# Mamba background turns placed anew, GpSimd's refinement and normalisation in single steps, dt times u on VectorE

## The edit

The tables of turns get new numbers. GpSimd's `normalise`, which did the five steps of the Newton refinement and four normalisations at one chunk, is split: `refine_rms` does one step at each of five chunks, `normalise(i, j)` one tile at each of four. `times_u` (delta times u) moves from GpSimd's list to VectorE's.

```diff
-        NORM = -76
-        XNT = [-70, -68]
-        XNT_OUT = [-65, -64]
-        IN = [(-63, -63), (-55, -55), (-51, -51), (-48, -47)]
-        TAP = [-58, -53, -49, -44]
-        CONV = [(-57, -56, -55), (-51, -49, -49), (-48, -48, -47), (-43, -42, -42)]
-        HALO = -60
-        SILU_CONV = -41
-        SILU_GATE = 79
-        XD = (-39, -39, -39, -38)
+        NEWTON = [-96, -91, -90, -88, -87]
+        NORM = [-80, -79, -76, -75]
+        XNT = [-66, -64]
+        XNT_OUT = [-63, -62]
+        IN = [(-60, -59), (-55, -55), (-53, -53), (-49, -48)]
+        TAP = [-57, -53, -51, -45]
+        CONV = [(-56, -56, -55), (-52, -51, -50), (-50, -49, -46), (-44, -43, -43)]
+        HALO = -59
+        SILU_CONV = -42
+        SILU_GATE = 78
+        XD = (-40, -39, -38, -38)
         XD_OUT = -37
-        BCT = -14
-        BCT_OUT = -13
-        Z = [-34, -31, -27, -19]
-        Z_OUT = [-33, -29, -25, -16]
-        SLOPE = [-32, -28, -23, -14]
-        LOGS = [-30, -25, -21, -13]
-        SERIES = [-31, -25, -16, -13]
-        REPLACE = [-29, -21, -15, -12]
-        FINISH = [-28, -20, -14, -11]
-        TIMES = [-27, -18, -13, -10]
-        UT = [-23, -13, -10, -8]
-        UT_OUT = [-20, -11, -8, -7]
-        SQUARE = [-127, -118, -111, -109]
-        RMS_LOG = -81
-        RMS = -79
-        XB = -29
-        OPEN = [5, 5, 7, 9]
-        GATE = [(48, 48), (50, 50), (52, 53), (55, 57)]
-        GATE_OUT = [49, 52, 54, 58]
+        BCT = -32
+        BCT_OUT = -31
+        Z = [-36, -30, -29, -22]
+        Z_OUT = [-34, -28, -26, -21]
+        SLOPE = [-32, -26, -22, -20]
+        LOGS = [-32, -27, -23, -15]
+        SERIES = [-30, -23, -19, -16]
+        REPLACE = [-29, -21, -18, -14]
+        FINISH = [-27, -19, -15, -10]
+        TIMES = [-25, -18, -12, -9]
+        UT = [-19, -16, -11, -8]
+        UT_OUT = [-17, -15, -8, -7]
+        SQUARE = [-113, -112, -111, -110]
+        RMS_LOG = -98
+        RMS = -97
+        XB = -39
+        OPEN = [4, 7, 8, 8]
+        GATE = [(43, 44), (46, 47), (48, 50), (57, 59)]
+        GATE_OUT = [46, 48, 51, 62]
         KEEP_Y = [67, 68, 71, 72]
-        TURN = [84, 88, 90, 103]
-        TURN_OUT = [85, 89, 92, 104]
-        MO = [(86, 86), (100, 100), (106, 106), (108, 110)]
-        MO_OUT = [89, 101, 109, 112]
+        TURN = [82, 87, 96, 105]
+        TURN_OUT = [83, 89, 99, 108]
+        MO = [(84, 85), (94, 95), (102, 103), (109, 109)]
+        MO_OUT = [88, 97, 107, 111]
...
-            def normalise(i):
+            def refine_rms(i, step):
+                if step == 0:
+                    pool.wait_ge(inverse, 2 * (i + 1))
+                    pool.tensor_scalar(half_sq[:, :], mean_sq[:, :], -0.5 / D, -0.5 * EPS, ALU.mult, ALU.add).then_inc(refine, 1)
+                elif step == 1:
+                    pool.wait_ge(inverse, 2 * (i + 1))
+                    pool.tensor_tensor(error[:, :], inv_rms[:, 1, :], inv_rms[:, 1, :], ALU.mult).then_inc(refine, 1)
+                else:
+                    pool.wait_ge(refine, 5 * i + step)
...
+            def normalise(i, j):
                 u, g0, m, h = item_at(i)
-                if i > 0:
-                    pool.wait_ge(bg_full, filled("xnT", i - 1, KD - 1))
-                if i >= 3:
-                    pool.wait_ge(bg_full, filled("mo", i - 3, JT - 1))
...
-                pool.wait_ge(refine, 5 * (i + 1))
-                for j in range(JT):
-                    pool.tensor_scalar(xn[:, j, :], xin[:, u, h * JT + j, :],
-                                       inv_rms[:, 1, j:j + 1], 1.0, ALU.mult, ALU.mult).then_inc(normed, 1)
+                if j == 0:
+                    if i > 0:
+                        pool.wait_ge(bg_full, filled("xnT", i - 1, KD - 1))
+                    if i >= 3:
+                        pool.wait_ge(bg_full, filled("mo", i - 3, JT - 1))
+                    pool.wait_ge(refine, 5 * (i + 1))
+                pool.tensor_scalar(xn[:, j, :], xin[:, u, h * JT + j, :],
+                                   inv_rms[:, 1, j:j + 1], 1.0, ALU.mult, ALU.mult).then_inc(normed, 1)
...
-            def times_u(i, f):
-                pool.wait_ge(dt_ready, i * KI + f + 1)
-                pool.wait_ge(xm_ready, i * KI + f + 1)
-                pool.tensor_tensor(dtu[:, f, :], dt[:, i % 2, f, :], xm[:, f, :], ALU.mult).then_inc(dtu_ready, 1)
...
-                for i, j in turns_of(c, [NORM]):
-                    normalise(i)
-                for i, f in turns_of(c, TIMES):
-                    times_u(i, f)
+                for i, step in turns_of(c, NEWTON):
+                    refine_rms(i, step)
+                for i, j in turns_of(c, NORM):
+                    normalise(i, j)
...
+            def times_u(i, f):
+                dve.wait_ge(dt_ready, i * KI + f + 1)
+                dve.tensor_tensor(dtu[:, f, :], dt[:, i % 2, f, :], xm[:, f, :], ALU.mult).then_inc(dtu_ready, 1)
...
+                for i, f in turns_of(c, TIMES):
+                    times_u(i, f)
```

More of the change, by code:

```diff
@@ L753, in add_bias @@
                     .then_inc(xb_ready, 1)
-            def normalise(i):
-                u, g0, m, h = item_at(i)
-                if i > 0:
-                    pool.wait_ge(bg_full, filled("xnT", i - 1, KD - 1))
-                if i >= 3:
-                    pool.wait_ge(bg_full, filled("mo", i - 3, JT - 1))
[L761 to L769, removed]
-                pool.wait_ge(refine, 5 * (i + 1))
-                for j in range(JT):
-                    pool.tensor_scalar(xn[:, j, :], xin[:, u, h * JT + j, :],
-                                       inv_rms[:, 1, j:j + 1], 1.0, ALU.mult, ALU.mult).then_inc(normed, 1)
@@ new lines, in refine_rms @@
+            def refine_rms(i, step):
[7 more added lines that the diff above has]
+                    pool.wait_ge(refine, 5 * i + step)
+                    if step == 2:
+                        pool.tensor_tensor(error[:, :], error[:, :], half_sq[:, :], ALU.mult).then_inc(refine, 1)
+                    elif step == 3:
+                        pool.tensor_scalar(error[:, :], error[:, :], 1.5, 1.0, ALU.add, ALU.mult).then_inc(refine, 1)
+                    else:
+                        pool.tensor_tensor(inv_rms[:, 1, :], inv_rms[:, 1, :], error[:, :], ALU.mult).then_inc(refine, 1)
```

## What the kernel has to compute

```python
xz = rmsnorm(x, w) @ in_w.T + in_b
xm, res = split(xz)
xm = silu(depthwise_conv4(xm) + conv_b)
x_dbl = xm @ xp_w.T                       # 64 for dt, 16 for B, 16 for C
delta = softplus(x_dbl[..., :64] @ dt_w.T + dt_b)
h = h * exp(delta * A) + (delta * xm) * Bm      # scan over the tokens
y = sum_states(h * Cm) + xm * D_ssm
out = (y * silu(res)) @ out_w.T + out_b
x1 = x + mamba(rmsnorm(x, norm1_w));  out2 = mamba(rmsnorm(x1, norm2_w))
```

## Where the time went without the edit

| | before |
|---|---|
| median of three runs | 3183.14 us (3173.59 to 3184.85) |
| profiled execution, its own time | 3185.47 us |
| span of the profile | 3183.7 us |
| granted TensorE clock, mean | 0.947 of full |
| TensorE busy | 2728.7 us, 86% |
| VectorE busy | 2018.5 us, 63% |
| ScalarE busy | 1974.1 us, 62% |
| GpSimd busy | 1819.7 us, 57% |
| scans, 1024 (L1759) | 639.0 + 609.5 us |
| weighing by C, 1024 (L805) | 1135.6 us |

### Profiler output for the unedited kernel

How to read it: one execution, slowest core, us unless ns; L and a number is a source line. 1 busy time by engine, 2 the same in 40 slices (tenths; PEclk the granted TensorE clock), 3 DMA queues, 4 the chain that set the end, 5 groups by cost and what they waited for, 6 DMA issues and landing times.

```text
span 3183.7 us, 48837 instructions
## 1 busy us (share of the span) xinstructions
PE 2728.7 (86%) x16702; PEld 2160.4 (68%) x16703; DVE 2018.5 (63%) x2844; ACT 1974.1 (62%) x3641; POOL 1819.7 (57%) x2000
## 2 busy tenths in 40 slices
PE   4788888888889888889888887989988789999985
PEld 2566666666666666666666666566565688899974
DVE  3788899888889888888888885444444500000007
ACT  3878888988888878888988874223223123333334
POOL 2788788888788889788888785010110022222225
PEclk9899999999999999999999998998998589999998
DMA  3011111111111111111111111010110122422124
GB/s 93 27 38 41 37 44 41 41 54 45 50 41 44 39 45 43 34 45 43 38 55 47 49 47 59 27 53 11 43 40 10 46 73 78 135 81 71 65 66 141
DMA packets 118610, 165.45 MB, mean 52 GB/s; under 512 B 13675, under 2 KB 78443, under 8 KB 118419
## 3 DMA queue, kind: packets, MB, share of 16 engines
q1 hardware_dynamic: 96690, 124.63, 12.3%
q10 hardware_dynamic: 14864, 19.61, 1.9%
q0 software_dynamic: 6864, 18.75, 1.9%
HBM read 127.04 MB, written 26.48 MB: 48 GB/s over the span
## 4 chain that ended last, share of the span: by engine, by line
PE 50%; POOL 19%; DVE 15%; issue 8%; ACT 4%; DMA 1%; SPq 1%; DVEq 0%; POOLq 0%; ACTq 0%
PE psD L1211 14%; POOL arena L805 12%; DVE arena L1759 8%; PE psD L1550 7%; PE psD L1333 5%; PE psA L1350 4%; POOL arena L784 3%; PE psD L1288 3%; PE psA L1211 3%; DVE arena L1721 2%; PE psD L1427 2%; POOL arena L790 2%; PE psD L1448 2%; PE psD L1271 2%; PE psD L1298 2%
## 5 line engine op out<-in xcount | busy, mean ns | idle before, releaser
L805 POOL TENSOR_TENSOR arena<-arena 128x512 f32<-128x512 f32 x1024 | 1135.6, 1129 | 10.3
L1333 PE MATMUL psD<-ident,arena 128*128 128x128 f32 x4096 | 652.0, 282 | 229.4 <-DVE arena L1759 218.2
L1333 PEld LDWEIGHTS psD<-ident,arena 128*128 128x128 f32 x4096 | 463.9, 142 | 510.2 <-DVE arena L1759 286.9
L1027 ACT ACTIVATE arena<-arena,negA 128x512 f32<-128x512 f32 x1024 | 709.4, 712 | 10.7 <-DVE arena L1759 10.1
L1759 DVE TENSOR_TENSOR_SCAN arena<-arena,carry,psD 128x512 f32<-128x512 f32 x512 | 639.0, 1270 | 93.8 <-PE psA L1350 87.5
L1759 DVE TENSOR_TENSOR_SCAN arena<-arena,psD 128x512 f32<-128x512 f32 x512 | 609.5, 1210 | 124.1 <-PE psA L1350 105.0
L1350 PE MATMUL psA<-ident,arena 128*128 128x128 f32 x4096 | 622.9, 275 | 19.5 <-POOL arena L805 19.4
L1017 ACT ACTIVATE arena<-arena,bc 128x512 f32<-128x512 f32 x640 | 455.9, 713 | 121.7 <-PE psD L1333 120.6
L1350 PEld LDWEIGHTS psA<-ident,arena 128*128 128x128 f32 x4096 | 483.0, 142 | 28.5 <-POOL arena L805 27.9
L1211 PE MATMUL psD<-arena 128*128 128x128 f32 (+3 forms) x2808 | 425.3, 306 | 40.6 <-POOL strip L745 30.0
L1211 PEld LDWEIGHTS psD<-arena 128*128 128x128 f32 (+1 forms) x2808 | 379.6, 193 | 89.7 <-issue 67.0
(11 more groups left out here) (229 smaller groups left out, 3475.2 us busy)
## 6 DMA issues: line engine op xcount, KB each, us to landing
arena<-c_dram SPq DMA_DIRECT2D x256, 256.0 KB, 3.2
arena<-in_W ACTq DMA_DIRECT2D x16, 1024.0 KB, 6.8
write_w_sb<-write_w_sb SPq DMA_DIRECT2D x72, 128.0 KB, 2.0
arena<-in_x SPq DMA_DIRECT2D x8, 1024.0 KB, 7.1
arena<-ys_dram SPq DMA_DIRECT2D x16, 512.0 KB, 5.2
arena<-x_dram SPq DMA_DIRECT2D x7, 1024.0 KB, 5.7
x_dram<-arena SPq DMA_DIRECT2D x8, 512.0 KB, 3.3
o_dram<-arena SPq DMA_DIRECT2D x32, 128.0 KB, 1.7
```

The lines of the kernel that those rows point to most:

```text
L805: pool.tensor_tensor(h_ring[:, c % H_SLOTS, :], h_ring[:, c % H_SLOTS, :], c_rows[:, v % C_SLOTS, :], ALU.mult).then_inc(c_weighed, 1)
L1027: act.activation(da_ring[:, c % DA_SLOTS, :], dt[:, i % 2, f, :], ACT.Exp, scale=negA[:, f, n:n + 1]).then_inc(da_ready, 1)
L1333: mm = pe.transpose(psD[:, c % FILL_BANKS, j * P:(j + 1) * P], g[:, (c // KI) % 2, j, c % KI * P:(c % KI + 1) * P], ident[:, :])
```

## Measured

The kernel now needs 3.0% less time.

| | before | after |
|---|---|---|
| median | 3181.18 us (4 runs) | 3083.92 us (4 runs, 3082.32 to 3086.82) |
| span of the profile | 3183.7 us | 3082.3 us |
| first scan to last scan's end of the loop | 1865.5 us | 1774.2 us |

The ratio is 0.9698, 95% interval 0.9678 to 0.9718: 97 us or 3.0% faster. The scan loop gave 91 us of the profile's 101. The rest lies outside it, where single profiles of kernels with the same later stages differ by up to 15 us (1221 to 1236 us from the last scan to the end), so it is not explained further.

The account below looks back on a forecast made before the run. No engine alone bounds the scan loop; time is lost in handing over between engines. 16 items times minus 2 us or so (3 off, 0 from the product's move with 1 of slippage) is minus 32: 3151 us, between 3090 and 3215.

Parts of the forecast that it names:

- The spread of the turns: Scan loop: background turns spread out, B and C's transpose apart from those of dt times u; minus 0 to 1 us an item.
- The sum of 2 us an item: Scan loop total: 3 us off, 0 from the product's move with 1 of slippage; 16 times minus 2, minus 32 us.
- The burst on GpSimd: Refinement and four normalisations in a row on GpSimd delay sums and scans; one operation a chunk saves about 3 of 3.6 us.
- the three gaps behind the burst: Scan gaps of 1.33, 0.51 and 1.73 us after GpSimd's refinement and normalisations; about 3 of those 3.6 us should be saved.
- The product of dt and u: Moved to VectorE: minus 3 us where GpSimd leads, plus 4 where VectorE leads, minus 1 for a transpose's wait; counted as even.
- the wait of the transpose behind the product: TensorE's transpose that followed the product of dt and u on GpSimd: its wait was put at minus 1 us an item.
- The rival: VectorE sets the pace in chunks 34 to 55, 5 us an item paid almost whole, less 2 saved: 3230 us; slower 0.27.

## Afterwards

### Why the prediction was wrong

I forecast faster, 3151 us, between 3090 and 3215. The kernel took 3083.92 us, 97 us less than before where I had 32, and below the range.

**The main cause** is the new placement of the background turns, which say at which of an item's 64 chunks (one scan each) an engine does a piece. With the new table alone, in the old code, the kernel took 3126.5 us, 54 of the 97 us. Its core is one place: in the kernel before, VectorE sums the halos at the start of an item (2.9 us between two scans) while TensorE has nothing to do but wait (2.97 us), in eight of the 14 items looked at, and only then does TensorE come to two openings of y in one chunk, behind which VectorE waits 3.5 us. The new table puts one opening and half a projection beside the halo sums. Moving the openings alone gave 28 us. With the new rows from the transposes of xn to the convolution and the openings, and the first output rows, the kernel took 3119.36 us, 60 us off: the rest of the table (softplus, gate, later outputs) brought nothing net without the other two parts, as among other things it made TensorE wait for the product (below). Chunks 0 to 7 of an item fell from 16.4 to 12.0 us over the whole change, which is 4.4 of its 5.9 us an item.

**The spread of the turns, forecast at 0 to 1 us an item.** This is the step that failed. The sum of 2 us an item took nothing for it, and with the new table alone it measured 54 us, 3.4 an item over 16 items. I looked at one stretch of the timeline, that of the normalisations, and priced the table by a guess. The chain of waits that I had before me held the collision in the open: in the chain from 900 to 1160 us the openings stood with 1.79 us in one piece, near an input projection of 1.72, and at its end the halo sums, a fill of 1.11 and more openings stood in a row. What was missing was to set each engine's list beside the other's, chunk by chunk.

**The burst on GpSimd (refinement and four normalisations in a row), forecast at 3 us an item saved (48 in all).** The sign was right and the size was not. One operation a chunk gave 6 us when it stood alone between the old turns, where TensorE then waited 1.32 us for the last normalisation; with the new table, where the transposes of xn come nine chunks or more after the last normalisation, it gave 19.5 us (3126.5 to 3107.0), 1.2 an item. I took the three gaps behind the burst (1.33, 0.51 and 1.73 us) as saved. With one operation a chunk and nothing else changed, they measured 0.35, 0.51 and 1.62 us, and a new one of 1.62 us came behind them: only the first went with the burst.

**The product of dt and u, forecast as even.** Moved to VectorE, it gave 13 us alone and 23 us with the rest in place (3107.0 to 3083.9). I gave VectorE 4.9 us an item for it. An operation measured 0.80 us alone and 1.14 us in the changed kernel, against my 1.23, and VectorE's other work rose by only 2.7 and 3.5 us, as its remaining operations on two SBUF operands became cheaper: with the product off GpSimd, the four additions that complete dt fell from 4.1 to 3.1 us an item in the changed kernel. And 2.7 to 3.5 us of VectorE's idle time an item went. With the product alone moved, a weighing in chunks 48 to 55 began 8.6 us after its scan in place of 10.3, and beside the rest 7.6 in place of 9.0. I had put the wait of the transpose behind the product at 1 us an item. With the product on GpSimd TensorE waited there 0.35 us an item in the old table but 3.0 in the new one, which places the last two of these transposes one chunk behind their products in place of three and two. In the changed kernel, where VectorE makes the product, that wait is gone. So a good part of the 23 us is a wait that the new table itself had brought. In chunks 48 to 63 the item got 1.1 us faster by the move, in chunks 32 to 47 0.7 us slower.

**The rival, that VectorE would set the pace in chunks 34 to 55 and the kernel take 3230 us.** As a mechanism this was there, and I gave it too little. In items 1 to 14 chunks 34 to 55 took 42.7 us after the change against 40.0 before, and VectorE idled for 1.0 us of them, so it did set the pace there and the item paid 2.7 us, where the rival had 5. Its work in these chunks was 41.7 us, not the 48 of the rival. The other chunks gave back more: the last eight fell from 12.9 to 11.1 us, the first eight by 4.4. Over the item VectorE still idled 8.5 us.

**TensorE's clock**, which I left out, took part. In items 1 to 14 the lower level was granted for 68 us in the kernel before and 38 after. Of the 68, 34 lay in chunks 0 to 7 of the eight items with halo sums; of the 38, none did. A fill at the lower level took 1.11 us against 0.66, and 16 opening matmuls, most of them at it, 3.18 against 1.95, so 0.4 to 0.5 us is lost in each us of it. Two runs that left the halo sums and the openings where they were had three such items in which the lower level was not granted there. Those eight chunks took 15.8, 16.0 and 16.8 us in them, against 17.2 to 19.7 in the kernel before. By the means (16.2 and 18.6) the lower clock is an estimated 19 of the 62 us that chunks 0 to 7 gave. The time at the lower level in the whole loop is no measure of the gain: with the new table alone it was still 65 us, at other chunks, though these items gave 56 us. Nor did a long wait always stand ahead of it: in the changed kernel TensorE waited nowhere in these items for more than 1.7 us, and the lower level was granted 11 times. The clock was not varied by itself, so its share is an estimate.

Not settled: some 10 us of the profile's 101 lie outside the loop, no more than single profiles differ there. And the parts add up only in the order in which they were taken, as each of the two moves measured more with the new table than without it, and the two values of some 20 us are good to some 10. From the first to the last scan in the profiles, the 91 us are 61 for the table, 19 for the single steps and 11 for the product.

### What to carry to other kernels

Where two engines feed each other through short rings, price a background operation by what the partner can do meanwhile: the halo sums took as long after the openings had moved, and the gap of 3.5 us behind them was gone. Lay both engines' lists side by side for a whole period before pricing a table of turns, and take the period at which the pace differs between otherwise equal rounds (13.5 against 18.6 us here) as the first place to look. Be careful with half of such a table: here a good half beside an old half lost 10 us, and with six numbers more it gained 60. And a turn that suits an operation on one engine need not suit it on another: the product's transpose one chunk behind it cost TensorE 3.0 us an item with the product on GpSimd, and nothing with it on VectorE.

### What the runs showed of the hardware

Operations of VectorE on two SBUF operands have no fixed price while GpSimd works. The addition that completes dt (128x512) took from 0.66 to 1.63 us (10th and 90th percentile of its 64) in the kernel before, and the halo addition of 128x3 elements 0.16 us or 0.9 to 1.1; the latter's mean fell from 0.36 to 0.18 us where the new table put it. The convolution's taps, of nearly the same size, with one operand in PSUM, took 0.72 to 0.75 us in all runs:

```profile
L1724 DVE SCALAR_TENSOR_TENSOR arena<-psD,conv_w_sb,arena 128x510 f32<-128x510 f32 x17 | 12.4, 729 | 0.1
```

The length of the former goes with GpSimd's work. In items 1 to 14 of the changed kernel the 43 operations of 128x512 on two SBUF operands that began while GpSimd did nothing took 0.66 to 0.69 us, and those that began beside one of its operations up to 1.58. Of the 16 short additions of the halo sums in the kernel before, ten began while GpSimd was free and took 0.17 us; six began beside a weighing, took 0.94 to 1.07 us and ended 0.02 us after it. In all eight items the halo sums took 2.0 to 3.1 us before and 1.8 to 2.5 us after the change, though each of the five operations took only 0.14 to 0.17 us at its shortest. The Trainium skill ("SBUF — State Buffer", section "SBUF: two separate sides") says that VectorE's operations with two SBUF inputs and GpSimd's operations that read SBUF take turns on a shared pair of ports, each for a whole instruction. The trace agrees: the operations on two SBUF operands are the only ones whose duration spreads, and the excess, up to 1 us, is no longer than one weighing of GpSimd (1.12 us).
